# Routed attention and mixture on six row tiles per core, picked by factors made from row numbers

## The diff under test

`pick` holds three factors per core, one of them 1 and the others 0. They say whether the six tiles that this core goes on with start at tile 0, 1 or 2. They are made in the first stage from the first own row and the first window row. Projections, angles, rotations, keys and values stay on eight tiles. Query tiles are picked as they are turned: three products with a diagonal matrix (the identity times a factor) are summed in PSUM. Rows, slot weights and node rows are picked by multiply and add on VectorE. A query tile t of six sees t + 3 key blocks; the last three blocks of the mask are made from the factors.

```diff
+STARTS = 3
+NQ = NT - STARTS + 1
+LQ = NQ * P
+def picked_tiles(dve, S, out, source_of):
+    dve.tensor_scalar(out, source_of(0), S.pick[:, 0:1], None, ALU.mult)
+    for k in range(1, STARTS):
+        dve.drain()
+        last = dve.scalar_tensor_tensor(out=out, in0=source_of(k), scalar=S.pick[:, k:k + 1], in1=out, op0=ALU.mult, op1=ALU.add)
+    return last
...
 # load_phase
+            dve.tensor_tensor(lead[:], rows[:, 0, 0:1], rows[:, 1, 0:1], ALU.subtract)
+            dve.tensor_tensor(S.pick[:], past[:, 0:STARTS], past[:, 1:STARTS + 1], ALU.subtract)
...
 # attention_phase
-    tile_order = [t for pair in zip(range(NT // 2), reversed(range(NT // 2, NT))) for t in pair] if causal else list(range(NT))
+    tile_order = [t for pair in zip(range(NQ // 2), reversed(range(NQ // 2, NQ))) for t in pair]
     def keys(qt):
-        return P * (qt + 1) if causal else L
+        return P * (qt + STARTS)
+            picked_tiles(dve, S, S.x_picked[:], lambda k: S.x_tok[:, k:k + NQ, :])
+            tri = mask[:, L - P:L]
+            dve.tensor_scalar(mask[:, L - 3 * P:L - 2 * P], tri, S.pick[:, 0:1], None, ALU.mult)
+            dve.tensor_scalar(mask[:, L - 2 * P:L - P], tri, S.pick[:, 1:2], S.closed[:, 0:1], ALU.mult, ALU.add)
+            dve.drain()
+            dve.tensor_scalar(tri, tri, S.pick[:, 2:3], S.closed[:, 1:2], ALU.mult, ALU.add)
...
 # heads_finish_phase
-            for t in range(NT):
+            for t in range(NQ):
...
 # route_phase
-        qr, kr = ([sb(f"{n}{i}", [P, H, SL, D]) for i in range(2)] for n in ("qr", "kr"))
+        qr, kr = ([sb(f"{n}{i}", [P, H, SL, D]) for i in range(count)] for n, count in (("qr", STARTS + 1), ("kr", 2)))
+        turns_of = [(n, i) for n in range(NT) for i in range(2) if i or n >= STARTS - 1]
                     for j in range(4):
-                        mm = pe.transpose(ps[:, 6 + use % 2, j * P:(j + 1) * P], flat[:, 4 * g + j, :], S.ident[:])
+                        out = ps[:, 6 + use % 2, j * P:(j + 1) * P]
+                        if i:
+                            mm = pe.transpose(out, kr[n % 2][:, 4 * g + j].rearrange("p s k -> p (s k)"), S.ident[:])
+                            continue
+                        for k in range(STARTS):
+                            of = qr[(n - STARTS + 1 + k) % (STARTS + 1)]
+                            mm = pe.matmul(out, of[:, 4 * g + j].rearrange("p s k -> p (s k)"), diag[:, k, :], start=(k == 0), stop=(k == STARTS - 1))
...
                 if n + 1 < NT:
                     project(n + 1)
-                turn(n, 0)
+                if n >= STARTS - 1:
+                    turn(n, 0)
                 turn(n, 1)
...
+            for i in range(STARTS):
+                pool.tensor_tensor(diag[:, i, :], S.ident[:], S.pick[:, i:i + 1].broadcast_to([P, P]), ALU.mult)
...
 # mixture_phase
-        GROUPS = L // BANK
+        GROUPS = -(-LQ // BANK)
+        tiles = [min(4, NQ - 4 * g) for g in range(GROUPS)]
-                        pe.matmul(ps[:, use % 4, :], w1[:, x, c * P:(c + 1) * P], xg[:, 0, :], start=True, stop=True).then_inc(up_done, 1)
+                        pe.matmul(ps[:, use % 4, 0:tiles[g] * P], w1[:, x, c * P:(c + 1) * P], xg[:, 0, 0:tiles[g] * P], start=True, stop=True).then_inc(up_done, 1)
-                    for j in range(4):
+                    for j in range(tiles[g]):
...
 # gather_phase
+            for i in range(2):
+                dve.tensor_scalar(rows_of[:, i, :], index[:, i, :], S.row_shift[:, i:i + 1], 0.0, ALU.add, ALU.max).then_inc(moved, 1)
...
 # program
-            finish_phase(nc, S, "l2f_end", y, 0, None, None, x_rows, turn=False)
+            finish_phase(nc, S, "l2f_end", y, 0, None, None, x_rows, nt=NQ, turn=False)
```

More of the change, by code:

```diff
@@ L100, in _ @@
             sp.dma_start(S.mask[:, L - P:L], consts["tri"]).then_inc(masked, 16)
+            for i, kind in enumerate(("own_rows", "window_rows")):
+                sp.dma_start(rows[:, i, :], consts[kind]).then_inc(rows_loaded, 16)
             sp.wait_ge(loaded, 32)
@@ L109, in _ @@
             dve.memset(S.xT[:], 0.0).then_inc(zeroed, 1)
+            dve.wait_ge(rows_loaded, 32)
+            dve.tensor_tensor(lead[:], rows[:, 0, 0:1], rows[:, 1, 0:1], ALU.subtract)
+            dve.memset(past[:, 0:1], 1.0)
+            dve.memset(past[:, STARTS:], 0.0)
+            dve.drain()
+            for k in range(1, STARTS):
+                dve.tensor_scalar(past[:, k:k + 1], lead[:], float(k * P), None, ALU.is_ge)
+            dve.drain()
+            dve.tensor_tensor(S.pick[:], past[:, 0:STARTS], past[:, 1:STARTS + 1], ALU.subtract)
+            dve.tensor_scalar(S.closed[:], past[:, 1:STARTS], -BIG, BIG, ALU.mult, ALU.add)
+            dve.tensor_tensor(lead[:], past[:, 1:2], past[:, 2:3], ALU.add)
+            dve.drain()
+            for i in range(2):
+                dve.tensor_scalar(S.row_shift[:, i:i + 1], lead[:], float(-P), None, ALU.mult)
+            dve.drain()
         @block.tensor
@@ L122, in transpose_x_pe @@
 def transpose_x_pe(pe, S, ps, transposed, rows, nt):
-    for g in range(nt // 4):
-        for j in range(4):
+    for g in range(-(-nt // 4)):
+        for j in range(min(4, nt - 4 * g)):
             mm = pe.transpose(ps[:, 4 + g, j * P:(j + 1) * P], rows[:, 4 * g + j, :], S.ident[:])
@@ L130, in transpose_x_act @@
 def transpose_x_act(act, S, ps, transposed, nt):
-    for g in range(nt // 4):
+    for g in range(-(-nt // 4)):
+        w = min(BANK, nt * P - g * BANK)
         act.wait_ge(transposed, g + 1)
-        act.activation(S.xT[:, 1 + g * BANK:1 + (g + 1) * BANK], ps[:, 4 + g, :], ACT.Copy)
+        act.activation(S.xT[:, 1 + g * BANK:1 + g * BANK + w], ps[:, 4 + g, 0:w], ACT.Copy)
 class Normaliser:
@@ L446, in attention_phase @@
         qk_dt = BF16 if slots == 1 else F32
-        qT = [sb(f"qT{b}", [P, slots * L], qk_dt) for b in range(2)]
+        qT = [sb(f"qT{b}", [P, slots * LQ], qk_dt) for b in range(2)]
         kT = [sb(f"kT{b}", [P, slots * L], qk_dt) for b in range(2)]
@@ L456, in attention_phase @@
         if slots > 1:
-            weight = [sb(f"weight{b}", [P, NT, slots]) for b in range(2)]
+            weight = [sb(f"weight{b}", [P, NQ, slots]) for b in range(2)]
             weight_ready = [sem("weight_ready0"), sem("weight_ready1")]
@@ L563, in scores @@
                 b, qt = jobs[n % J]
-                if n % NT == 0 and part == 0:
+                if n % NQ == 0 and part == 0:
                     pe.wait_ge(qk_ready[b], (n // J + 1) * 16 * n_dma)
@@ L697, in lowest @@
                 n_keys = keys(qt)
-                if bias_rows is not None and n % NT == 0:
+                if bias_rows is not None and n % NQ == 0:
                     dve.wait_ge(bias_ready[b], 16 * (n // J + 1))
@@ L1994, in route_phase @@
         node_stored = sem("node_stored")
+        diagonals = sem("diagonals")
         QUADS = H // 4
+        turns_of = [(n, i) for n in range(NT) for i in range(2) if i or n >= STARTS - 1]
+        turn_place = {x: place for place, x in enumerate(turns_of)}
         block = ctx.enter_context(nc.Block())
@@ L2004, in _ @@
             sp.dma_start(wkv[:, KV * D:], weights[2]).then_inc(loaded, 16)
-            sp.wait_ge(node_ready, 4)
+            sp.wait_ge(node_ready, 3)
             for dram, rows in zip((qm_dram, km_dram), node):
                 sp.dma_start(dram, rows[:]).then_inc(node_stored, 16)
[L2008 to L2013, removed]
+            for n, i in turns_of:
+                tile, dram = ((n - STARTS + 1, q_dram), (n, k_dram))[i]
+                sp.wait_ge(staged, (turn_place[n, i] + 1) * QUADS)
+                sp.dma_start(dram[:, :, tile * P:(tile + 1) * P], stage[i][tile % 2][:]).then_inc(stored[i][tile % 2], 16)
+            for i, tiles in enumerate((NQ, NT)):
                 for buf in range(2):
-                    sp.wait_ge(stored[i][buf], 16 * NT // 2)
+                    sp.wait_ge(stored[i][buf], 16 * tiles // 2)
             sp.wait_ge(node_stored, 32)
@@ L2088, in stage_out @@
             def stage_out(n):
-                for i in range(2):
-                    if n >= 2:
-                        act.wait_ge(stored[i][n % 2], n // 2 * 16)
+                for i, tile in enumerate((n - STARTS + 1, n)):
+                    if tile < 0:
+                        continue
+                    if tile >= 2:
+                        act.wait_ge(stored[i][tile % 2], tile // 2 * 16)
                     for g in range(QUADS):
-                        use = (2 * n + i) * QUADS + g
+                        use = turn_place[n, i] * QUADS + g
                         act.wait_ge(turned, use + 1)
-                        act.activation(stage[i][n % 2][:, 4 * g:4 * g + 4, :].rearrange("k j n -> k (j n)"), ps[:, 6 + use % 2, :], ACT.Copy).then_inc(staged, 1)
+                        act.activation(stage[i][tile % 2][:, 4 * g:4 * g + 4, :].rearrange("k j n -> k (j n)"), ps[:, 6 + use % 2, :], ACT.Copy).then_inc(staged, 1)
```

(14 more changed lines are left out.)

98 lines of the change are left out of this document (55 added, 43 removed).

## The program it belongs to

```python
x = _layernorm(x + _L2_attn_ref(x, ...))   # routed attention, causal, B=2, N=1024, 16 heads of 64, 4 kv heads
x = _layernorm(x + _L2_ffn_ref(x, ...))    # mixture of 8 experts, each row on its own
x = _layernorm(x + _L3_attn_ref(x, ...))   # windows of 64 rows, stride 32
x = _layernorm(x + _L3_ffn_ref(x, ...))    # six layers, each looking back 32 rows

def _L2_attn_ref(x, wq, wk, wv, wr, wo):
    q, k, v = ...                                       # k, v repeated over groups of 4 heads
    tk_vals, tk_idx = jax.lax.top_k(logits, TOP_K)      # 2 of 4 nodes a row and head
    tk_w = jax.nn.softmax(tk_vals, axis=-1)
    for n in range(K_NODES):
        p = pos[..., n]                                 # position of the row in its node
        qr, kr = q * c + _rotate_half(q) * s, k * c + _rotate_half(k) * s
        scores = jnp.einsum('bhid,bhjd->bhij', qr, kr) * SCALE
        scores = jnp.where(causal[None, None] & mk, scores, NEG)
        outs.append(jnp.einsum('bhij,bhjd->bhid', jax.nn.softmax(scores, axis=-1), v))
    y = (tk_w[..., None] * gathered).sum(axis=3)
    return y @ wo
```

## The kernel as it stood

| what | before |
|---|---|
| median of 3 runs | 3209.36 us (3200.9 to 3212.83) |
| the profiled execution, its own time | 3197.21 us |
| its span on the slowest core | 3195.3 us |
| spans of the 8 cores | 3176.8 to 3195.3 us |
| busy: TensorE, VectorE, ScalarE, GpSimd | 2530.2, 1955.9, 1756.1, 870.5 us |
| first key and query loads of the attention issued | at 1284.4 us |
| key loads of one head to the next, in mid-attention | 46.1 us (1452.87 to 1498.93) |
| output projection begins | by 2070 us |
| mixture's first load issued | at 2095.1 us |
| rows stored for the gather, gather's index load | at 2234.9 and 2238.9 us |
| key stores of the rotary stage, one tile to the next | 28.2 and 28.8 us (1202.03, 1230.20, 1258.99) |

### Profiler output for the unedited kernel

How to read it: one execution, slowest core, us unless ns; L and a number is a source line. 1 busy time by engine, 2 the same in 40 slices (tenths; PEclk the granted TensorE clock), 3 DMA queues, 4 the chain that set the end, 5 groups by cost and what they waited for, 6 DMA issues and landing times. The chain is left out here.

```text
span 3195.3 us, 45526 instructions; the slowest of 8 cores (3176.8 to 3195.3 us)
## 1 busy us (share of the span) xinstructions
PE 2530.2 (79%) x13768; PEld 1646.8 (52%) x13768; DVE 1955.9 (61%) x5451; ACT 1756.1 (55%) x4270; POOL 870.5 (27%) x847
## 2 busy tenths in 40 slices
PE   4898588865994333899999999978548898989896
PEld 1223366651223222366666666656327777777775
DVE  3884577744633997377777777622335666666664
ACT  1686376732551223377777777622226777777773
POOL 4110554411000688000000000000036455555550
PEclk6899799975765566599999999989659999999997
DMA  5110100002000122111101101010020000000000
GB/s 97 19 8 1 65 1 1 1 3 80 2 1 17 53 79 79 42 29 29 28 15 29 29 22 28 1 53 4 14 79 2 27 28 15 21 15 28 8 1 4
DMA packets 73755, 84.87 MB, mean 27 GB/s; under 512 B 8525, under 2 KB 59642, under 8 KB 72314
## 3 DMA queue, kind: packets, MB, share of 16 engines
q1 hardware_dynamic: 70666, 76.71, 9.6%
q10 hardware_dynamic: 2592, 4.72, 0.4%
q0 software_dynamic: 256, 0.52, 0.1%
HBM read 56.71 MB, written 25.10 MB: 26 GB/s over the span
## 5 line engine op out<-in xcount | busy, mean ns | idle before, releaser
L580 PE MATMUL l2a_att_ps<-l2a_att_kT,l2a_att_qT 68*128 68x512 f32 (+3 forms) x1536 | 578.8, 517 | 17.3 <-DMA l2a_att_kT<-l2a_k_node 17.3
L580 PEld LDWEIGHTS l2a_att_ps<-l2a_att_kT,l2a_att_qT 68*128 68x128 f32 x1536 | 274.8, 199 | 231.5 <-issue 201.4
L654 ACT ACTIVATE l2a_att_other<-l2a_att_ps 128x512 f32<-128x512 f32 (+3 forms) x384 | 184.4, 489 | 242.5 <-PE l2a_att_ps L580 242.5
L715 DVE TENSOR_TENSOR l2a_att_s<-l2a_att_ps,l2a_att_other 128x512 f32<-128x512 f32 (+3 forms) x384 | 208.5, 555 | 154.4 <-ACT l2a_att_other L654 150.7
L720 DVE CUSTOM_DVE_ANT_0 l2a_att_s<-l2a_att_s,mask 128x128 f32<-128x128 f32 (+7 forms) x256 | 194.2, 759 | 34.1 <-issue 0.5
L550 POOL COPY l2a_att_weight<-l2a_weight 128x16 f32<-128x16 f32 x16 | 10.6, 664 | 690.3 <-PE l2a_att_ps L611 690.1
L643 ACT ACTIVATE l2a_att_s<-l2a_att_s,l2a_att_least 128x128 f32<-128x128 f32 (+7 forms) x256 | 197.4, 771 | 0.0
L1287 DVE CUSTOM_DVE_ANT_0 l3f_layers_s<-l3f_layers_ps,l3f_layers_mask 128x160 f32<-128x160 f32 x384 | 109.0, 321 | 142.8 <-PE l3f_layers_ps L1129 136.4
L1797 DVE CUSTOM_DVE_ANT_0 l0a_att_dump<-l0a_att_ps,l0a_att_bias 128x1024 f32<-128x1024 f32 x128 | 153.3, 1218 | 29.0 <-PE l0a_att_ps L1642 24.2
L1249 ACT ACTIVATE l3f_layers_s<-l3f_layers_s,l3f_layers_low 128x160 f32<-128x160 f32 x384 | 160.1, 418 | 15.1 <-DVE l3f_layers_low L1287 13.6
L1150 PE MATMUL l3f_layers_ps<-l3f_layers_v,l3f_layers_pT 128*128 128x64 f32 x768 | 141.6, 266 | 31.8 <-ACT l3f_layers_pT L1263 30.5
(11 more groups left out here) (569 smaller groups left out, 6428.3 us busy)
## 6 DMA issues: line engine op xcount, KB each, us to landing
l3f_layers_wqkv<-in_L_ffn_Wqkv SPq DMA_DIRECT2D x6, 1536.0 KB
l2a_q<-l2a_route_q_stage SPq DMA_DIRECT2D x8, 1024.0 KB
l2a_k<-l2a_route_k_stage SPq DMA_DIRECT2D x8, 1024.0 KB, 5.3
l2a_att_qT<-l2a_q SPq DMA_DIRECT2D x16, 512.0 KB
l2a_att_kT<-l2a_k SPq DMA_DIRECT2D x16, 512.0 KB
l2f_w<-in_L_ffn_W SPq DMA_DIRECT2D x2, 2048.0 KB
l3f_layers_wo<-in_L_ffn_Wo SPq DMA_DIRECT2D x6, 512.0 KB, 3.6
l0a_att_bias<-l0a_vec SPq DMA_DIRECT2D x16, 128.5 KB
```

Source lines behind the costliest of these rows:

```text
L580: mm = pe.matmul(banks[:, c, 0:w], qT[b][0:K, at:at + P], kT[b][0:K, c * L + k0:c * L + k0 + w], start=True, stop=True)
L654: act.activation(other[:, use % 2, 0:w], unit_banks(use)[:, 1, 0:w], ACT.Copy).then_inc(other_ready, 1)
L715: dve.tensor_tensor(x[:, k0:k0 + w], banks[:, 0, 0:w], other[:, use % 2, 0:w], ALU.min).then_inc(unit_read, 1)
```

## On the chip

| | before | changed |
|---|---|---|
| median of 6 runs | 3211.1 us | 3099.99 us |
| a second session: median of 7 and of 4 runs | 3199.38 us | 3144.14 us (3098.52 to 3254.71) |
| the profiled executions that the stages are read from | 3197.21 us | 3098.52 us |

The changed kernel takes 0.97 of the time before, 95% interval 0.9647 to 0.9754. The forecast was 3114 us. In some executions the cores of a die show a lower granted clock and the time is longer: in the first profile of the changed kernel (3140.79 us) cores 0 to 3 show 0.81 in the mixture, so its stage lengths are read from its second profile (3098.52 us), in which no core shows that. Medians of whole sessions scatter by some 15 us, where the stage lengths that an edit leaves alone agree within 3 us as medians of the cores, so the experiments are judged by stages.

A forecast was written before the change was run, and what follows sets the result against it. TensorE was taken to bound attention and mixture, VectorE the rotary stage. Terms -63 - 29 - 5 + 5 + 1 = -91 gave 3118 us; a possible clock gain moved it to 3114 us, range 3078 to 3132.

The forecast's parts named there:

- gain into the attention: Attention: six query tiles do 33 key blocks where eight did 36; 3.8 us a head, times 16, minus 63 us.
- the mixture's matmuls: Mixture: columns fall by a quarter on two matmul lines holding 59.8 + 59.4 us, so minus 29 us.
- the output projection and the norms: The output projection drops 16 of 64 products and the norms get shorter: minus 5 us.
- what the picking adds: Plus 5 us for turning queries and picking operations; plus 1 for picking in the load, attention's head and gather.
- TensorE is the limit: Mid-attention TensorE is busy 505.35 of 508 us, in the mixture 50.00 of 50; VectorE limits the rotary stage.
- do not save a quarter: Attention: query tiles see 3 to 8 key blocks instead of 1 to 8, only 8.3% less work.
- the gain of one head: Attention: a head of 46.1 us loses 3 of 36 blocks, 3.8 us, at most 4.1.
- eight fewer score matmuls a head: Attention: 40 fuller score matmuls a head for 48 take a little more off, at most 4.1 us a head.
- The clock gain: Attention's first 70 us at half clock: busier TensorE ahead may bring full clock sooner, up to 34 us; one in four.
- The cost of picking: Rotary stage: turning query tiles by products nearly hides behind VectorE; last tile and picking operations add 2 to 9 us.
- The exposed tile: Rotary stage: the last query tile's 48 products, 11 to 22 us a tile, are not hidden behind VectorE's 28.5 us cadence.

## Looking back

### Why the prediction was right, and where it was not

In this part a block is 128 keys, and a job is the work of one query tile of one head. The granted clock is given as a share: 0.50 is 1.2 GHz, 1.00 is 2.4 GHz.

The prediction put 63 us of gain into the attention, 29 into the mixture's matmuls and 5 into the output projection and the norms, less 6 for what the picking adds, and came to 3114 us. Measured were 3100 us, inside the range of 3078 to 3132. In the same terms the stages gave 69 us, 27.5 and 5, less 2.

**The main cause: TensorE is the limit, and the attention gives it 33 blocks of keys in six jobs a head instead of 36 in eight.** Attention and output projection went from 810.4 to 737.9 us, the larger part of the 100 us. In mid-attention TensorE was busy 505.35 of 508 us before and 427.00 of 427 us after. With three blocks added to the same eight jobs of the kernel before, a head took 49.09 us for 46.06: time follows the blocks. Six tiles of eight do not save a quarter, because the dropped tiles are those with the fewest keys; the prediction said so rightly.

**The term that was mis-sized is the gain of one head.** It was put at 3.8 us, at most 4.1; it is 4.79 (46.06 to 41.27). The upper figure allowed for eight fewer score matmuls a head. They are worth almost nothing: with every wide score matmul of the changed kernel cut in two, 64 more passes a head cost 0.19 us, 3 ns each. What the estimate lacked is the cost of a job. From two kernels that differ by two jobs of three blocks (49.09 us a head for 39 blocks in eight jobs, 41.27 us for 33 in six), a block costs 1.19 us and a job 0.35 us at full clock. The block's price is borne out by the records (1.20 us); the job's price rests on that fit and is some 0.3 us. Dropping three blocks and two jobs is 3.56 + 0.70 = 4.26 us. The remaining 0.5 us was lost only by the kernel before; 0.24 us of it is transposes that wait for ScalarE's copy behind the scores of a tile with one block. Where the other 0.3 us went, and what the cost of a job consists of, was not isolated.

**The clock gain, given one chance in four, did not come; the clock came later instead.** The prediction hoped that a busier TensorE ahead of the attention would bring the full clock sooner. TensorE did get busier, its granted clock near the stage's end rose from 0.60 to 0.90, and an idle stretch of 17 to 19 us between the stages threw this away: the attention started at 0.50 in both kernels. With twenty matmuls added to fill that stretch, the attention started at full clock and took 706 to 717 us for 738, and the kernel 3079.72 us. Without them the half clock now lasts 85 to 87 us after the first scores, for 67 to 70 before. So the first two heads gained 2.2 us where twice 4.79 would have been 9.6. That the later rise comes from the longer run of scores at the start (51.5 us for 41.3) fits these figures but was not tested; on two cores of one run with the same scores the clock rose some 18 us sooner.

**Luck.** By the mis-sized head alone the attention would have gained 77 us, 14 more than the 63 forecast; the loss of 7 us at its start, which the prediction did not have, took back half. Two errors of opposite sign brought the total nearer to the forecast.

**The mixture's matmuls gave 27.5 us, for 29 forecast.** With its norm the stage became 29.2 us shorter; with the mixture and its norm alone put back on eight tiles the stage took 144.7 us for 114.6, and its two matmul lines 60.4 + 59.4 us for 46.6 + 45.1. Here every dropped tile has the same work, and close to a quarter of it went. The output projection and the norms gave the 5 us that were forecast: 3.2 us ahead of the mixture and the other 1.7 us in its stage, the latter with its waits.

**The cost of picking came out below the low end in size, and in another place.** The prediction put 2 to 9 us on the rotary stage, for the 48 products of the last query tile, which were thought exposed, and the picking operations. The exposed tile is a step that failed. The stage grew by 1.8 us, but with the products replaced by transposes it was no shorter (273.7 for 272.7 us). In the loop TensorE was 20.34 us busy in 30, behind VectorE's 29.16, at a clock of 0.8 to 0.9. At the last tile it waited 8.6 us for the keys that GpSimd rotates when it had no products, and 1.6 us or less with them, so they fill a wait. What shows is VectorE's own picking: the node rows take 4.4 us instead of 2.5, ahead of the loop.

### What to carry to other kernels

When tiles of unequal work are dropped, count columns, then add the number of jobs times a cost of a job, and take that cost from two kernels' cadence rather than from the busy time of narrow matmuls, which holds overlapping tails. Extra TensorE work in a stage that VectorE bounds can be free: here it tripled a step, and the stage took 272.7 us with it and 273.7 us without. Look at the granted clock on both sides of a stage boundary: here, behind 17 to 19 us of idle TensorE, the attention took 738 us, and with unused matmuls in the gap 711 us in the median of the cores, for 2 us more in the stage ahead.

### What the runs showed of the hardware

- A TensorE that was busy 10.00 of every 10 us with float32 scores alone stayed at 1.2 GHz (granted 0.50) for 41 and 52 us at the head of the attention, on all eight cores of the kernel before and of the changed one. It went to 2.4 GHz 26 to 29 us and 33 to 35 us after that, when transposes and products had joined. On two cores of the kernel whose queries are turned by plain transposes it was 15 us. Once at 2.4 GHz, it stayed there through 26 us of scores alone in the kernel with the filled gap. The Trainium skill, "TensorE: Matmul & The Clock Gate", section "Part 1: The HAM clock gate", says that the clock rises with sustained matmul activity and falls after idle time. The trace agrees with the fall (0.89 ahead of the gap, 0.50 behind it), and not with the rise, as back-to-back score matmuls alone did not bring it. What in the later work raised the clock was not tested.
- In the records a float32 transpose is one pass and a full float32 product two: 16 transposes of a key tile are 16 records, 48 products of a query tile 96.
- Busy times of narrow matmuls are not what they add: passes of 128, 256, 384 and 512 columns show busy times of 0.159, 0.263, 0.370 and 0.474 us, yet cutting one into two adds 0.003 us.
